# Sorting with one wait per graph, two PSUM copies on VectorE instead of ScalarE, and a new order of node steps

**Profiler page.** One profiled execution on the slowest core, in us unless ns is written; L12 is line 12 of the kernel. 1 busy time (PEld: TensorE's weight loads), 2 busy tenths in 40 slices (PEclk: granted clock), 3 DMA queues, 4 the chain that ended last, 5 costly groups with the idle time before them and its releaser, 6 DMA issues.

```text
span 1342.0 us, 33796 instructions
## 1 busy us (share of the span) xinstructions
PE 1244.3 (93%) x10255; PEld 662.6 (49%) x10255; DVE 1231.9 (92%) x4996; ACT 1266.0 (94%) x1927; POOL 783.2 (58%) x1173
## 2 busy tenths in 40 slices
PE   3899999999999999999999999999999999999985
PEld 2545455455545445545445554545554554554532
DVE  6799999999999999999999999999999999999764
ACT  1599999999999999999999999999999999999994
POOL 1156656666666656666566665666666655666664
PEclk9999999999999999999999999999999999999997
DMA  2000111110011110001111001111001111000000
GB/s 68 21 18 16 29 33 33 33 33 4 28 32 32 32 32 12 24 28 32 32 32 29 7 28 32 32 32 32 4 28 32 32 32 32 14 22 28 20 13 16
DMA packets 78683, 35.57 MB, mean 27 GB/s; under 512 B 37392, under 2 KB 78352, under 8 KB 78608
## 3 DMA queue, kind: packets, MB, share of 16 engines
q1 hardware_dynamic: 78608, 34.78, 9.2%
HBM read 22.19 MB, written 12.58 MB: 26 GB/s over the span
## 4 chain that ended last, share of the span: by engine, by line
PE 49%; ACT 27%; issue 12%; DVE 11%; POOL 1%; ACTq 0%; POOLq 0%; DVEq 0%
PE ps_v L898 12%; PE ps_v L909 9%; ACT hbuf L658 7%; ACT wbuf L663 6%; PE ps_a L935 5%; ACT sbuf L653 5%; PE ps_a L945 4%; PE ps_arg L888 4%; DVE srt_w L1207 3%; PE ps_b L1040 3%; PE ps_b L1059 2%; DVE srt L1200 2%; ACT sq L675 2%; ACT pexp L741 2%; ACT ranked L712 2%
## 5 line engine op out<-in xcount | busy, mean ns | idle before, releaser
L653 ACT ACTIVATE sbuf<-ps_v,b1c 128x1024 f32<-128x1024 f32 x288 | 338.0, 1174 | 17.8 <-PE ps_v L898 17.8
L898 PE MATMUL ps_v<-ebuf,w1z 64*128 64x512 f32 x1152 | 331.5, 643 | 0.0
L658 ACT ACTIVATE hbuf<-sbuf 128x1024 f32<-128x1024 f32 x288 | 323.0, 1122 | 0.0
L909 PE MATMUL ps_v<-hbuf,w2bd 64*64 64x512 f32 x2304 | 315.5, 618 | 3.4 <-ACT wbuf L663 3.3
L663 ACT ACTIVATE wbuf<-ps_v 128x1024 f32<-128x1024 f32 x288 | 309.2, 1074 | 2.2 <-PE ps_v L909 2.2
L1374 DVE SCALAR_TENSOR_TENSOR t<-wbuf,einv,t 128x512 f32<-128x512 f32 x288 | 217.1, 754 | 1.4
L522 POOL TENSOR_TENSOR var<-var,eps 128x4 f32<-128x4 f32 x128 | 36.9, 289 | 297.0 <-DVE var L1280 297.0
L649 ACT ACTIVATE ebuf<-ps_arg 128x512 f32<-128x512 f32 x288 | 190.9, 663 | 2.7 <-PE ps_arg L888 2.7
L888 PEld LDWEIGHTS ps_arg<-ranked,c16s 128*128 128x128 f16 x1792 | 82.8, 98 | 218.5 <-issue 216.1
L565 POOL TENSOR_TENSOR prod<-t 128x256 f32<-128x256 f32 x160 | 129.4, 809 | 89.3 <-DVE t L1374 89.3
L1207 DVE MATCH_REPLACE8 srt_w<-srt,srt_w 128x128 f32<-128x128 f32 x640 | 169.5, 279 | 0.0
(11 more groups left out here) (200 smaller groups left out, 2465.0 us busy)
## 6 DMA issues: line engine op xcount, KB each, us to landing
adj_t<-in_adj SPq DMA_DIRECT2D x32, 256.0 KB, 2.9
adj_c<-in_adj SPq DMA_DIRECT2D x32, 256.0 KB, 3.4
x_t<-in_x SPq DMA_DIRECT2D x32, 128.0 KB, 2.9
x_h<-x SPq DMA_DIRECT2D x32, 128.0 KB, 1.7
x_h<-h SPq DMA_DIRECT2D x32, 128.0 KB, 1.7
out<-ofin SPq DMA_DIRECT2D x32, 128.0 KB, 2.0
c16s<-in_table SPq DMA_DIRECT2D x1, 576.0 KB, 4.8
c32s<-in_table SPq DMA_DIRECT2D x1, 387.0 KB, 5.4
```

The costliest lines, as they stand in the source:

```text
L653: act.activation(sbuf1[q][:, :], ps_v1[:, :], ACT.Exp, bias=b1c[:, 0:1]).then_inc(s1_done, 1)
L658: act.activation(hbuf[q][:, :], sbuf1[q][:, :], ACT.Ln, bias=1.0).then_inc(h_done, 1)
L898: m = pe.matmul(ps_v1[:, 512 * i:512 * i + 512], w1z[k, i, :], e_of(u)[k, :], start=True, stop=True)
L909: m = pe.matmul(ps_v2[o, 512 * e:512 * e + 512], w2bd[k, k], hbuf[q][k, 512 * i:512 * i + 512], start=True, stop=True)
```

**Old kernel.**

| | us |
|---|---|
| median of 3 runs | 1343.13 (1341.39 to 1343.70) |
| the profiled execution's own time | 1343.85 |
| span of that execution | 1342.0 |
| ScalarE (ACT) busy | 1266.0 (94%) |
| TensorE (PE) busy | 1244.3 (93%) |
| VectorE (DVE) busy | 1231.9 (92%) |
| GpSimd (POOL) busy | 783.2 (58%) |
| granted TensorE clock, share of full | 0.991 |

**Reference program.**

```python
h = relu(layernorm(x)); x = x + cheb(h, adj, theta)     # order 3 Chebyshev: L@(L@(L@h)) terms, 4 theta matrices
h = relu(layernorm(x)); x = x + gcn(h, adj, kernel)     # D^-1/2 (A+I) D^-1/2 (h W), relu
h = relu(layernorm(x)); x = x + agnn(h, adj, beta)      # softmax(beta*cos(h_i,h_j) + mask + 10*adj) @ h
h = relu(layernorm(x)); x = x + schnet(h, adj, W1, b1, W2, b2)

def ssp(v): return softplus(v) - log(2)
# in schnet, for every pair (i, j) of a graph
e_k = exp(-10 * (adj[..., None] - centers) ** 2)        # 150 centers, 0.1 apart
w   = ssp(ssp(e_k @ W1 + b1) @ W2 + b2)                 # [i, j, 64]
out = sum over j of h[:, :, None, :] * w
```

**Change tried.** The sort steps kept one semaphore count per step of four graphs, and each step began with a one-column MEMSET into `gate` that carried the wait. Now each of the four MAX8 or MATCH_REPLACE instructions of a step increments the semaphore, waits for the instruction of its own graph in the step before, and the MEMSET is gone. The copies `copy_d1` and `copy_sR` from PSUM, 128x256 each, are issued by VectorE instead of ScalarE. Most node steps have other slots.

```diff
...
-PE_AT = {"adjT": 0, "cntT_mm": 2, "delta": 5, "hT0": 6, "rank_mm": 7, "cheb3": 9, "h2T_mm": 9, "cheb2": 13,
-    "nT_mm": 13, "cheb1": 14, "D_mm": 14, "rank_parts0": 14, "cheb0": 16, "dots": 19, "rank_parts1": 24, "hT1": 24,
-    "pT_mm": 24, "sT_mm": 27, "att_mm": 27, "hw": 28, "sperm": 29, "permT": 30, "gcn_mm": 32}
-ACT_AT = {"copy_adjT": 4, "ln_square_A1": 5, "copy_cntT": 6, "ln_square_B1": 8, "copy_hT0": 11, "norm_square": 12,
-    "twice_b3": 12, "copy_h2T": 13, "copy_nT": 16, "twice_b2": 17, "copy_d1": 19, "log21": 19, "log_D": 19,
-    "recip_D": 20, "copy_ranked0": 21, "log20": 21, "ln_square_A2": 25, "exp_logits": 27, "copy_ranked1": 28,
-    "copy_pT": 28, "copy_sR": 29, "copy_hT1": 29, "ln_square_B2": 33, "copy_permT": 35}
-DVE_AT = {"lnA1": 0, "counts": 1, "lnB1": 1, "ln_var_A1": 1, "ln_out_A1": 3, "count_adj": 4, "ranks": 5,
-    "ln_var_B1": 5, "split_parts": 6, "ln_out_B1": 6, "max0": 7, "norms": 10, "perms": 12, "remove0": 13, "max1": 14,
-    "remove1": 14, "max2": 17, "degrees": 18, "remove2": 19, "cosines": 19, "max3": 19, "remove3": 19, "cheb_x1": 20,
-    "logits": 20, "row_max": 22, "shift": 22, "ln_var_A2": 23, "max4": 24, "remove4": 26, "attend": 28, "max5": 28,
-    "combine": 29, "ln_var_B2": 29, "gcn_y": 30, "remove5": 34, "check_ranked": 35, "gcn_x2": 35, "max6": 35,
-    "ln_out_B2": 35}
-POOL_AT = {"ln_power_A1": 0, "ln_power_B1": 2, "norm_power": 8, "norm_rows": 12, "close_sums": 18, "ln_power_A2": 20,
-    "degree_power": 22, "degree_scale": 23, "ln_power_B2": 29, "count_sum": 33}
+PE_AT = {"adjT": 0, "cntT_mm": 0, "delta": 5, "hT0": 7, "cheb3": 8, "h2T_mm": 8, "rank_mm": 10, "cheb2": 11,
+    "nT_mm": 11, "rank_parts0": 12, "cheb1": 13, "D_mm": 13, "dots": 15, "cheb0": 16, "rank_parts1": 22, "hT1": 23,
+    "pT_mm": 23, "sT_mm": 24, "att_mm": 25, "hw": 28, "sperm": 28, "permT": 30, "gcn_mm": 32}
+ACT_AT = {"ln_square_A1": 5, "copy_cntT": 5, "ln_square_B1": 6, "copy_adjT": 8, "copy_hT0": 10, "norm_square": 11,
+    "twice_b3": 11, "copy_h2T": 11, "copy_nT": 14, "twice_b2": 14, "log21": 14, "log_D": 17, "recip_D": 18,
+    "copy_ranked0": 21, "ln_square_A2": 23, "exp_logits": 24, "copy_ranked1": 26, "copy_pT": 27, "copy_hT1": 29,
+    "ln_square_B2": 34, "log20": 35, "copy_permT": 35}
+DVE_AT = {"lnA1": 0, "counts": 0, "lnB1": 0, "ln_var_A1": 1, "ln_var_B1": 2, "split_parts": 2, "ln_out_A1": 5,
+    "ln_out_B1": 5, "max0": 5, "remove0": 5, "ranks": 6, "norms": 7, "count_adj": 8, "max1": 9, "perms": 10,
+    "remove1": 11, "max2": 12, "copy_d1": 14, "degrees": 15, "remove2": 15, "max3": 15, "cosines": 16, "logits": 16,
+    "row_max": 16, "cheb_x1": 17, "shift": 17, "remove3": 18, "max4": 19, "remove4": 21, "ln_var_A2": 22, "max5": 24,
+    "copy_sR": 26, "remove5": 28, "attend": 29, "combine": 30, "ln_var_B2": 32, "gcn_y": 32, "max6": 34,
+    "check_ranked": 35, "gcn_x2": 35, "ln_out_B2": 35}
+POOL_AT = {"ln_power_A1": 0, "ln_power_B1": 0, "norm_power": 6, "norm_rows": 7, "close_sums": 14, "degree_power": 17,
+    "ln_power_A2": 26, "count_sum": 27, "degree_scale": 28, "ln_power_B2": 30}
...
         srt_w = sb("srt_w", [128, G, N])
-        gate = sb("gate", [128, 1])
         srt = sb("srt", [128, G, TOP])
...
         WZ = 11
-        SORT_STEPS = 2 * (TOP // 8) - 1
+        SORT_STEPS = G * (2 * (TOP // 8) - 1)
         N_CONST = 16 * (G + 10 + 1)
...
-            def copy_d1(T, k, p):
-                act.wait_ge(g1_pe, T + 1)
-                act.copy(d1[:, :, :].rearrange("n g f -> n (g f)"), ps_a[:, 0:256]).then_inc(g1_done, 1)
-
...
-
-            def copy_sR(T, k, p):
-                act.wait_ge(sT_pe, T + 1)
-                act.mul(sR[:, :, :].rearrange("n g m -> n (g m)"), ps_rank[:, 0:256], 8.0).then_inc(sR_done, 1)
...
             twice_b2(*t0)
-            copy_d1(*t0)
             rbf(0, 0, 0)
...
                         at("twice_b2", twice_b2, *n)
-                        at("copy_d1", copy_d1, *n)
                         at("copy_hT1", copy_hT, n[0], 1)
...
                         at("log21", log2, *b, 1)
-                        at("copy_sR", copy_sR, *b)
                     if nxt:
...
             log2(*of(NT // 2 - 1, 1), 1)
-            copy_sR(*of(NT // 2 - 1, 1))
...
                     upto(dve, parts_done, T)
-                else:
-                    dve.wait_ge(sort_step, SORT_STEPS * T + 2 * r)
-                dve.memset(gate[:, :], 0.0)
                 for g in range(G):
-                    m = dve.max(srt[:, g, 8 * r:8 * r + 8], (srt_w if r else adj_t[p])[:, g, :])
-                m.then_inc(sort_step, 1)
+                    if r:
+                        dve.wait_ge(sort_step, SORT_STEPS * T + G * (2 * r - 1) + g + 1)
+                    dve.max(srt[:, g, 8 * r:8 * r + 8], (srt_w if r else adj_t[p])[:, g, :]).then_inc(sort_step, 1)
...
             def sort_remove(T, k, p, r):
-                dve.wait_ge(sort_step, SORT_STEPS * T + 2 * r + 1)
-                dve.memset(gate[:, :], 0.0)
                 for g in range(G):
-                    m = dve.match_replace(srt_w[:, g, :], srt[:, g, 8 * r:8 * r + 8], (srt_w if r else adj_t[p])[:, g, :], 0.0)
-                m.then_inc(sort_step, 1)
+                    dve.wait_ge(sort_step, SORT_STEPS * T + G * 2 * r + g + 1)
+                    dve.match_replace(srt_w[:, g, :], srt[:, g, 8 * r:8 * r + 8], (srt_w if r else adj_t[p])[:, g, :], 0.0)\
+                        .then_inc(sort_step, 1)
...
+            def copy_d1(T, k, p):
+                dve.wait_ge(g1_pe, T + 1)
+                dve.tensor_copy(d1[:, :, :].rearrange("n g f -> n (g f)"), ps_a[:, 0:256]).then_inc(g1_done, 1)
+
...
+
+            def copy_sR(T, k, p):
+                dve.wait_ge(sT_pe, T + 1)
+                dve.tensor_scalar(sR[:, :, :].rearrange("n g m -> n (g m)"), ps_rank[:, 0:256], 8.0, None, ALU.mult)\
+                    .then_inc(sR_done, 1)
...
                 sort_round(*of(0, 1), r)
+            copy_d1(*t0)
             cheb_x1(*t0)
...
                         at("check_ranked", check_ranked, *n)
+                        at("copy_d1", copy_d1, *n)
                         at("cheb_x1", cheb_x1, *n)
...
                     if not first:
+                        at("copy_sR", copy_sR, *b)
                         at("combine", combine, *b)
...
                 tree(NT - 1, UNITS - 1, (1 + UNITS - 1) % 2, i)
+            copy_sR(*of(NT // 2 - 1, 1))
             combine(*of(NT // 2 - 1, 1))
...
             dve.wait_ge(check_step, CHECKS * NT)
...
```

**Estimate beforehand.** ScalarE was taken to bound the kernel, TensorE and VectorE close behind. A period 0.38 us shorter over 31 periods gives 11.8 us, the shorter first sort about 1 us: 1343.1 - 12.8 = 1330.3 us, range 1318 to 1345 us.

**Outcome.** About level: a run takes 0.27% less time than it did.

| | us |
|---|---|
| median before (14 runs) | 1343.34 (1341.39 to 1344.79) |
| median after (14 runs) | 1339.10 (1337.59 to 1341.79) |
| ratio after to before | 0.9973, 95% interval 0.9966 to 0.9979 |
| span of the profiled execution, before and after | 1342.0 and 1337.9 |

The account below looks back on a forecast made before the run.

Parts of the forecast that it names:

- This step of the forecast, 1 us: Sort before the first period: one dependent chain, its shortening gives about 1 us more.
- ScalarE sets the period, so less work there shortens it: ScalarE, busy 39.42 of 39.80 us, bounds the kernel; losing two copies would allow about 39.26 us a period.
- The price of the copies: Per period, `copy_sR` and `copy_d1`: ScalarE loses 0.27 us each, 0.54 in all; VectorE gains 0.34 each, 0.68 in all.
- the sum had 0.46: VectorE's sort steps, per period: three drains of 0.12 us go, 0.36 us, and thirteen MEMSETs, perhaps 0.1 us.
- VectorE grows by 0.2 us, its own limit is near 39.1 us: VectorE, per period: copies add 0.68 us, drains and MEMSETs leave; it has room if the new order adds no waits.
- waits in the new order: Three evenly loaded engines won't be free of waits, so a period of about 39.42 us was expected, not 39.26.
- The rival, that the new order by itself makes ScalarE wait: From the runs with copies back on ScalarE: waits of 0.7 to 1.1 us, period 40.2 us or more; no chance given.
- The danger that was named: `copy_d1` late in VectorE's queue, inside the Chebyshev chain: ScalarE waits 0.9 us a period, about 1354 us; slower had chance 0.16.

**Why the forecast had the direction and three times the size.**

The forecast: ScalarE sets the period, two copies of 0.27 us each leave it, VectorE has room for them, a period falls by 0.38 us and the start gains 1 us, 13 us in all. Measured: 3.6 us, none of it in the middle of the span. The step that failed is VectorE's: it grew by 0.9 us a period instead of 0.2, which put it into the loop that closes the period, and the 0.5 us that ScalarE lost came back as waiting.

- **The main cause of the 3.6 us.** About half is the shorter sort. The new sort steps alone, in the kernel before, made it 0.9987 (1.7 us faster) and started the first unit 1.39 us earlier; the whole change starts it 1.43 us earlier. Ahead of the first period the rounds of the sort are one dependent chain, and a round went from 2.08 to 1.81 us. This step of the forecast, 1 us, was right in kind and a little small. The rest, 1.9 us by the ratios, is the copies and the order together; it is little more than the measurement resolves (intervals 0.9966 to 0.9979 and 0.9978 to 0.9996), and the profiled spans of the two kernels, 1337.9 and 1338.1 us, don't show where it lies. At the end of the span a part of the difference can also be TensorE's granted clock (0.77 of full before, 0.82 after).
- **"ScalarE sets the period, so less work there shortens it" failed for the kernel after.** It was read from 39.42 us busy of 39.80, and for the kernel before that isn't refuted: ScalarE's busy time and one wait of 0.38 us for TensorE filled its period, though the chain that ended last was 49% TensorE and only 27% ScalarE. In the kernel after, ScalarE's busy time fell by 0.5 us a period and its waits for TensorE rose from 0.38 to 0.90 us, so that the period stayed (39.80 and 39.81 us). Even before, others had a small share: with 0.6 us of VectorE work left out of the kernel before, a period took 0.12 us less and the kernel 4.3 us less.
- **The price of the copies was right.** ScalarE's busy time fell by 0.5 us, each copy takes 0.34 us on VectorE, and adjacent sort steps no longer have a drain between them. With the new sort steps alone VectorE's busy time fell by 0.42 us a period, where the sum had 0.46 (0.36 for the drains, and 0.1 for the MEMSETs, for which it showed no row). These terms were not where the sum broke.
- **"VectorE grows by 0.2 us, its own limit is near 39.1 us" failed.** Its busy time grew by 0.9 us a period, from 38.1 to 39.0, and it waits only 0.27 us of a period, where it had waited 0.98. Reckoned as the forecast did, as the period without these waits, its limit came to 39.54 us. Left out was the part where GpSimd holds it up: `h<-xc,rstd`, the layernorm output, went from 0.40 to 0.88 us and `logit` from 0.74 to 1.04 us, 0.78 us a period together, though both are unchanged. `h` now starts 0.12 us into a product on GpSimd and ends only 0.28 us after it. The Trainium skill, page "SBUF — State Buffer", section "SBUF: two separate sides", says that VectorE instructions with two SBUF inputs (against a GpSimd instruction that reads SBUF) or in a two-port mode contend with GpSimd's for a shared pair of ports, an exclusive lock for a whole instruction. The traces agree where they bear on it: with four MAX8 put between `x<-x,gcn` and `h`, `h` took 0.41 us, and the next fp32 instruction between SBUF tensors, the comparison `nz`, went from 0.26 to 0.74 us, while MAX8 beside the same products kept its 0.27 us. Not all of the 0.78 us counts: where `logit` was short, VectorE waited 0.24 us for TensorE just behind it.
- **With that, VectorE closes the loop.** In the changed kernel it runs from the cosines to the norms of the next group, 31.3 us of a period of 39.65, without a wait; GpSimd (1.4 us) and TensorE (4.6 us) lead from there to ScalarE's logarithm `lnD`, for which ScalarE waits 0.7 to 1.1 us, and `lnD` leads to the next cosines. The chain that ended last is 53% VectorE, 11% before. The runs bear the loop out: GpSimd's and TensorE's pieces were the same when one VectorE step was moved (1.15 us on the mean and 4.62 us), and the period went with VectorE's piece: 34.04 us and a period of 39.81, 34.18 and 39.95, 35.07 and 40.84. With 0.6 us of VectorE work left out of the changed kernel a period took only 0.21 us less; but that work lay outside VectorE's piece, and 0.14 of the 0.21 us were GpSimd's. That the two stretched instructions cost the period the 0.38 us of the forecast is argued and not shown, as in the new order no run is without a stretch.
- **Copies and order only go together.** With the new sort in all four, the ratios to the kernel before are: old order with the copies on ScalarE 0.9987, on VectorE 1.0041; new order with the copies on ScalarE 1.0022, on VectorE 0.9973. The copies alone cost 7 us, the order alone 5 us, both together gain 1.9 us. In the middle of the span the four periods are 39.78, 39.96, 39.82 and 39.81 us: there the copies alone cost 0.18 us a period and the order alone 0.04. So most of the order's 5 us lie at the ends of the span, and a part of them can be the granted clock there (0.96 of full in the last period, against 1.00). The forecast priced the copies as if they cost the same in either order, and allowed 0.16 us a period for waits in the new order (39.42 instead of 39.26). The period came out 0.55 us above the 39.26. The rival, that the new order by itself makes ScalarE wait, is out as far as the period goes: with the copies back on ScalarE, in a slot that fits, the period was 39.82 us, no longer than with the copies on VectorE, and the wait 0.50 instead of 0.90 us. In the middle of the span moving the copies is worth nothing in the new order.
- **The danger that was named**, a wait of 0.9 us on ScalarE, did come (0.90 us), ahead of `lnD` and not at the Chebyshev products. The forecast had it as 0.9 us more. It was 0.5 us more, as ScalarE had waited 0.38 us before, ahead of `exp1`; so it took back what the copies gave and not more.

What stays open: what the period would be in the new order with no stretch at all. Three kernels each moved one VectorE step; one left the stretch where it was (0.9982), two handed it to `nz`, one of these with a wait for a load on top (1.0203) and one with a wait for TensorE (1.0010). None took it away. Nor is it shown by which links all of the 0.12 us a period came that the smaller VectorE work saved in the kernel before; 0.05 us of it is an earlier start of ScalarE's copy of `d1`.

**What to carry to other kernels.**

When three engines are each busy for 95% or more of a period, the busiest one needn't stay the bound when it is relieved: follow the chain of waits around one period, in the new order too, and ask which link a change shortens. Work taken from an engine outside that link comes back as its waiting, as 0.5 us did here. Where VectorE and GpSimd share a period, price a new order with their meetings, and put instructions that keep their time beside GpSimd (MAX8 here) where its products run.

**What the runs showed of the hardware.**

- In the new order the stretch was handed on, not lost: moved away from `h` (0.88 to 0.42 us), it appeared on `nz` (0.26 to 0.73 us), and with 0.6 us less VectorE work other instructions grew, the tree's among them, until the busy time was only 0.3 us lower. In the old order, in the kernel before, `h` and `logit` were short (0.40 and 0.74 us).
- It works both ways: beside VectorE's tree instruction GpSimd's power of 128x4 took 1.52 us instead of 1.01, and its products 0.99 and 0.96 us instead of 0.73 and 0.72.
- A wait on each of four MAX8 or MATCH_REPLACE8 costs nothing that shows: four MAX8 took 0.86 us with a wait on each and 0.87 us with one wait and a MEMSET for four, and a round of the sort 1.81 us against 2.08.
